# A last scan stage with one transposition per piece, a guessed inverse for a second piece, a residual on ScalarE, and matmuls whose product nobody reads

## What was changed

In the experts' head three and four matmuls whose product nobody reads go into TensorE's queue, before and after the transposition of the second group's rows; fourteen more follow the first group's projection in the last block. For pieces 0 and 1 TensorE transposes the rows once, into one bank, right behind the first chunk's second product; VectorE adds the two tables, from PSUM into SBUF, and ScalarE takes the exponentials in place. Piece 1 loses its reciprocal and gets the guess and the Newton step, which stand behind the feed-forward's update and the moments of the layernorm. The residual leaves TensorE: ScalarE's scaled rows are now `x + gate * layernorm(x)`, by a factor `1 + gate * rstd` and an offset `-gate * mean * rstd`, and VectorE's update adds the gated output bank to them. The router's logits are read in place without a copy, and the experts' hidden rows are formed for two batches at once.

```diff
@@ -1414,7 +1414,9 @@
...
         shared_first(2, 0)
+        m.keep_warm(pe, 1, 3)
         xt.tensor(pe, 1, lambda j: m.xn_all[:, G + j, :])
+        m.keep_warm(pe, 1, 4)
         pe.wait_ge(xt.lo_ready, xt.lo_at(2))
@@ -1803,30 +1805,39 @@
...
-    def tensor_tables(self, pe, n, start):
+    def tensor_tables(self, pe, n):
         m = self.m
...
         for kind, bank in enumerate(self.banks(n)):
-            mm = pe.matmul(bank[:, :], m.ident, self.table[:, kind, n % KC, :].unsqueeze(1).broadcast_to((P, G, P)), start=start, stop=not start, skip_group_check=True)
-            if not start:
-                mm.then_inc(self.raw, 1)
-
-    def tensor_exponents(self, pe, n, start):
+            pe.matmul(bank[:, :], m.ident, self.table[:, kind, n % KC, :].unsqueeze(1).broadcast_to((P, G, P)), start=True, stop=False, skip_group_check=True)
+
+    def tensor_exponents(self, pe, n):
         m = self.m
...
         pe.wait_ge(m.rows[g], self.norm.rows_at(G))
-        if n == 1:
-            pe.wait_ge(self.exps, 2)
         for bank in self.banks(n):
             for j in range(G):
-                mm = pe.matmul(bank[:, j * P:(j + 1) * P], m.xn_all[:, G * g + j, c * P:(c + 1) * P], m.ident, start=start and j == 0, stop=not start and j == G - 1, skip_group_check=True)
-            if not start:
-                mm.then_inc(self.raw, 1)
+                mm = pe.matmul(bank[:, j * P:(j + 1) * P], m.xn_all[:, G * g + j, c * P:(c + 1) * P], m.ident, start=False, stop=j == G - 1, skip_group_check=True)
+            mm.then_inc(self.raw, 1)
+
+    def tensor_rows(self, pe, n):
+        m = self.m
+        pe.wait_ge(m.rows[0], self.norm.rows_at(G))
+        pe.wait_ge(self.edges, 3 + n)
+        for j in range(G):
+            mm = pe.transpose(self.banks(n)[n][:, j * P:(j + 1) * P], m.xn_all[:, j, n * P:(n + 1) * P], m.ident)
+        mm.then_inc(self.edges, 1)
+
+    def vector_exponents(self, dve, n):
+        dve.wait_ge(self.edges, 4 + n)
+        dve.wait_ge(self.tables, 1)
+        for kind, into in enumerate((self.here(self.z[n]), self.e[n])):
+            dve.tensor_tensor(into, in_blocks(self.banks(n)[n][:, :], G), self.table[:, kind, n, :].unsqueeze(1).broadcast_to((P, G, P)), ALU.add).then_inc(self.raw, 1)
...
             act.wait_ge(self.raw, 2 * n + kind + 1)
-            act.activation(into, in_blocks(self.banks(n)[kind][:, :], G), ACT.Exp).then_inc(self.exps, 1)
+            act.activation(into, into if n < KC else in_blocks(self.banks(n)[kind][:, :], G), ACT.Exp).then_inc(self.exps, 1)
@@ -1867,12 +1878,12 @@
...
         act.activation(self.guess[n % 2], self.e[n], ACT.Ln, scale=math.exp(-self.MIDDLE)).then_inc(self.guess_ready, 1)
-        act.wait_ge(self.guess_ready, 2 * n - 3)
+        act.wait_ge(self.guess_ready, 2 * n - 1)
         act.activation(self.guess[n % 2], self.guess[n % 2], ACT.Exp, bias=self.minus_middle[:, 0:1], scale=-1.0).then_inc(self.guess_ready, 1)
...
         m = self.m
-        dve.wait_ge(self.guess_ready, 2 * n - 2)
+        dve.wait_ge(self.guess_ready, 2 * n)
         m.wait_steps(dve)
@@ -1913,8 +1924,8 @@
...
         m.used["f"] = L3F_ARENA
-        self.proj = per_group([P, G, ER + E])
-        self.logits = per_group([P, G, 2 * E])
+        self.proj = per_group([P, G, ER + 2 * E])
+        self.logits = [proj[:, :, ER:ER + 2 * E] for proj in self.proj]
         self.top = per_group([P, G, 8])
@@ -1929,6 +1940,8 @@
...
         self.offset = [m.sb(f"l3f_offset{g}", [P, G]) for g in range(NG)]
+        self.gain = [m.sb(f"l3f_gain{g}", [P, G]) for g in range(NG)]
+        self.minus_gate = m.sb("l3f_minus_gate", [P, 1])
         self.loaded, self.raw, self.xt_ready, self.pads = s("loaded"), s("raw"), s("xt"), s("pads")
@@ -1964,6 +1977,7 @@
...
     def vector_center(self, dve):
+        self.m.step(dve.tensor_scalar(self.minus_gate[:, :], self.gate, -1.0, None, ALU.mult))
         dve.wait_ge(self.centered, 1)
@@ -1997,25 +2011,24 @@
...
         for j in (2 * q, 2 * q + 1):
-            act.activation(self.proj[g][:, j, :], self.proj_bank(g, j), ACT.Copy, scale=m.group_rstd[g][:, j:j + 1]).then_inc(self.proj_ready, 1)
+            act.activation(self.proj[g][:, j, 0:self.ER + self.E], self.proj_bank(g, j), ACT.Copy, scale=m.group_rstd[g][:, j:j + 1]).then_inc(self.proj_ready, 1)
...
         dve.wait_ge(m.group_rstd_ready[g], self.norm.turn + 1)
-        dve.scalar_tensor_tensor(self.offset[g][:, :], m.group_mv[g][:, :, 0], -1.0, m.group_rstd[g][:, :], ALU.mult, ALU.mult).then_inc(self.offsets, 1)
+        dve.tensor_scalar(self.gain[g][:, :], m.group_rstd[g][:, :], self.gate, 1.0, ALU.mult, ALU.add).then_inc(self.offsets, 1)
+        dve.scalar_tensor_tensor(self.offset[g][:, :], m.group_mv[g][:, :, 0], self.minus_gate[:, 0:1], m.group_rstd[g][:, :], ALU.mult, ALU.mult).then_inc(self.offsets, 1)
...
         m = self.m
-        act.wait_ge(self.offsets, g + 1)
+        act.wait_ge(self.offsets, 2 * g + 2)
         for j in range(G):
-            act.activation(m.xn_all[:, G * g + j, :], m.X[:, G * g + j, :], ACT.Identity, bias=self.offset[g][:, j:j + 1], scale=m.group_rstd[g][:, j:j + 1]).then_inc(m.rows[g], 1)
+            act.activation(m.xn_all[:, G * g + j, :], m.X[:, G * g + j, :], ACT.Identity, bias=self.offset[g][:, j:j + 1], scale=self.gain[g][:, j:j + 1]).then_inc(m.rows[g], 1)
...
         dve.wait_ge(self.pads, 2 * NG)
-        m.step(dve.tensor_copy(self.logits[g][:, :, 0:E], self.proj[g][:, :, ER:ER + E]))
-        m.wait_steps(dve)
         for j in range(G):
@@ -2043,10 +2056,11 @@
...
         m.wait_steps(dve)
-        for j in range(G):
-            spread = self.weight[g][:, j, :].unsqueeze(2).broadcast_to((P, E, R))
-            down = self.proj[g][:, j, 0:ER].rearrange("p (e r) -> p e r", e=E)
-            dve.tensor_tensor(self.hidden[g][:, j, :].rearrange("p (e r) -> p e r", e=E), down, spread, ALU.mult).then_inc(self.hidden_ready, 1)
+        for q in range(G // 2):
+            two = slice(2 * q, 2 * q + 2)
+            spread = self.weight[g][:, two, :].unsqueeze(3).broadcast_to((P, 2, E, R))
+            down = self.proj[g][:, two, 0:ER].rearrange("p j (e r) -> p j e r", e=E)
+            dve.tensor_tensor(self.hidden[g][:, two, :].rearrange("p j (e r) -> p j e r", e=E), down, spread, ALU.mult).then_inc(self.hidden_ready, 2)
@@ -2060,24 +2074,18 @@
...
-    def tensor_residual(self, pe, g, free, count):
-        m = self.m
-        pe.wait_ge(free, count)
-        pe.wait_ge(m.rows[g], self.norm.rows_at(G))
-        for j in range(G):
-            pe.matmul(self.half(self.out_bank(g), j, D), m.ident, m.xn_all[:, G * g + j, :], start=j % 2 == 0, stop=False, skip_group_check=True)
-
     def tensor_out(self, pe, g):
...
             pe.wait_ge(self.turned_ready, G * g + j + 1)
-            pe.matmul(self.half(self.out_bank(g), j, D), self.hidden_t[g][:, j, :], self.up[:, :], start=False, stop=True, skip_group_check=True).then_inc(self.out_ready, 1)
+            pe.matmul(self.half(self.out_bank(g), j, D), self.hidden_t[g][:, j, :], self.up[:, :], start=j % 2 == 0, stop=True, skip_group_check=True).then_inc(self.out_ready, 1)
...
             dve.wait_ge(self.out_ready, G * g + 2 * q + 2)
-            dve.scalar_tensor_tensor(m.X[:, two, :], in_blocks(m.bank[self.out_bank(g) + q][:, :], 2), self.gate, m.X[:, two, :], ALU.mult, ALU.add).then_inc(m.done[g], 2)
+            dve.wait_ge(m.rows[g], self.norm.rows_at(G))
+            dve.scalar_tensor_tensor(m.X[:, two, :], in_blocks(m.bank[self.out_bank(g) + q][:, :], 2), self.gate, m.xn_all[:, two, :], ALU.mult, ALU.add).then_inc(m.done[g], 2)
@@ -2184,6 +2192,8 @@
...
         sc.scalar_set(act)
+        act.wait_ge(ff.used, CHUNKS + 3)
+        sc.scalar_guess(act, 1)
         sc.scalar_exps(act, 2)
@@ -2250,6 +2260,8 @@
...
         ff.vector_front(dve, k + 1)
+        sc.vector_exponents(dve, 0)
+        sc.vector_exponents(dve, 1)
         sc.vector_q(dve, 0)
@@ -2261,12 +2273,10 @@
...
         sc.vector_sums(dve, 1)
-        sc.vector_inverse(dve, 1, slice(0, G // 2))
         ff.vector_front(dve, k + 5)
-        sc.vector_inverse(dve, 1, slice(G // 2, G))
-        sc.vector_quotient(dve, 1)
         ff.update(dve, 1)
         sc.norm.moments(dve, 1)
+        sc.vector_refined(dve, 1)
         sc.update(dve, 0)
@@ -2332,12 +2342,10 @@
...
         ff.second(pe, k)
-        sc.tensor_exponents(pe, 0, True)
-        sc.tensor_tables(pe, 0, False)
+        for n in range(KC):
+            sc.tensor_rows(pe, n)
         ff.first(pe, k + 2)
         ff.second(pe, k + 1)
-        sc.tensor_exponents(pe, 1, True)
-        sc.tensor_tables(pe, 1, False)
         ff.first(pe, k + 3)
@@ -2348,15 +2356,15 @@
...
         for n in range(KC, 2 * KC):
-            sc.tensor_tables(pe, n, True)
+            sc.tensor_tables(pe, n)
         for n in range(KC, 2 * KC):
-            sc.tensor_exponents(pe, n, False)
+            sc.tensor_exponents(pe, n)
         for q in range(G // 2):
...
```

(4 more changed lines are left out.)

## What the kernel has to compute

```python
def _L1_ffn_ref(u, shared_w1, ...):        # block 4
    h = relu(einsum('td,ndf->ntf', flat, shared_w1) + shared_b1[:, None, :])
    out = flat + einsum('ntf,nfd->td', h, shared_w2) + shared_b2.sum(0)
    scores = sigmoid(flat @ centroids.T) + bias
    ...                                    # 16 routed experts, the best 4 of each row

def _wkv(w, u, k, v):                      # block 7, k = layernorm(x), v = ctx
    def step(carry, kv_t):
        p, q, o = carry
        kt, vt = kv_t
        no = maximum(o, u + kt)
        A = exp(o - no)
        E = exp(u + kt - no)
        y = (A * p + E * vt) / (A * q + E)
        no2 = maximum(w + o, kt)
        A2 = exp(w + o - no2)
        E2 = exp(kt - no2)
        return ((A2 * p + E2 * vt, A2 * q + E2, no2), y)

def _L3_ffn_ref(x, router_w, experts_down, experts_up):   # block 8
    logits = einsum('bsd,ed->bse', x, router_w)
    w, idx = top_k(logits, 2)
    w = softmax(w, axis=-1)
    w_full = sum(one_hot(idx, 8) * w[..., None], axis=2)
    h = einsum('bsd,edr->bser', x, experts_down)
    return x + einsum('bser,bse,erd->bsd', h, w_full, experts_up)

x = x + tanh(g_xattn[3]) * _L3_xattn_ref(..., _layernorm(x), ctx)
x = x + tanh(g_ffn[3]) * _L3_ffn_ref(_layernorm(x), ...)
```

## Where the time went without the edit

| what | value |
|---|---|
| time before, median of 3 | 461.93 us (460.38 to 465.78) |
| profiled execution, its own time / span | 463.08 us / 461.3 us |
| busy: TensorE, VectorE, ScalarE, GpSimd | 89%, 71%, 47%, 32% |
| chain that ended last | TensorE 44%, VectorE 33%, ScalarE 8%, issue 8% |
| granted TensorE clock, 165 to 170 us, 172 to 178 us | 1.00, 0.50 |
| granted TensorE clock, 388 to 434 us, 434 to 437 us, 437 to 446 us | 1.00, 0.58, 0.50 |
| granted TensorE clock, 446 to 450 us, 450 to 461 us | 0.73, 1.00 |
| VectorE busy, 400 to 416 us, 416 to 428 us | 14.99 of 16, 11.67 of 12 us |
| TensorE idle from the fourth block's first matmuls to the next, at 168 and at 170 us | 1.42 us, 2.01 us |

### Its profile

The page is one execution under the profiler, slowest core; times in us unless marked ns, Lnnn a source line. Parts: engine busy times, 40 slices in busy tenths (PEclk is TensorE's granted clock), DMA queues, the critical chain, the costliest instruction groups (busy, mean ns, idle before and its releaser), DMA issues.

```text
span 461.3 us, 7215 instructions
## 1 busy us (share of the span) xinstructions
PE 409.4 (89%) x2642; PEld 312.6 (68%) x2642; DVE 329.1 (71%) x696; ACT 218.7 (47%) x372; POOL 149.5 (32%) x147
## 2 busy tenths in 40 slices
PE   3999779989998969999999998998898898997685
PEld 1556567655554547877999987987786677784564
DVE  1745779977898975257677687667666486799985
ACT  1562113367776634345666646664643432331723
POOL 0161032655774011134444454665624000001000
PEclk9999999999999997999999999999998998999859
DMA  7920000031130100012333532324100000000002
GB/s 236 359 93 14 0 1 1 2 93 48 49 96 23 70 1 23 25 50 73 106 93 91 165 100 70 88 84 129 56 7 0 0 1 1 0 1 0 1 1 92
DMA packets 16099, 27.01 MB, mean 59 GB/s; under 512 B 2432, under 2 KB 7104, under 8 KB 16064
## 3 DMA queue, kind: packets, MB, share of 16 engines
q1 hardware_dynamic: 16064, 26.55, 18.8%
HBM read 25.43 MB, written 1.05 MB: 57 GB/s over the span
## 4 chain that ended last, share of the span: by engine, by line
PE 44%; DVE 33%; issue 8%; ACT 8%; DMA 3%; POOL 2%; SPq 1%; DVEq 0%; ACTq 0%; POOLq 0%
PE banks L1102 7%; PE banks L1104 6%; PE banks L1103 6%; DVE arena_f L1345 5%; PE banks L464 3%; PE banks L485 3%; PE banks L1027 3%; DVE arena_f L878 3%; PE banks L1681 3%; ACT arena_r L1292 2%; DVE xn_all L1090 2%; DVE stats L193 2%; DVE group_stats L1074 2%; DMA arena_r<-arena_r 1%; DVE arena_f L887 1%
## 5 line engine op out<-in xcount | busy, mean ns | idle before, releaser
L1222 POOL TENSOR_TENSOR arena_r<-arena_f,arena_r 128x512 fp32r<-128x512 f32 x47 | 63.6, 1353 | 95.4 <-ACT arena_r L1240 95.3
L1102 PE MATMUL banks<-xt_hi,arena_r 128*128 128x512 f32 x148 | 64.9, 439 | 6.2 <-DVE xt_lo L259 2.7
L1348 DVE TENSOR_TENSOR arena_r<-arena_f,arena_r 128x512 fp32r<-128x512 f32 x44 | 46.5, 1056 | 33.5 <-ACT arena_r L1292 33.5
L1102 PE MATMUL banks<-arena_r 128*128 128x256 f32 x200 | 57.4, 287 | 6.2 <-DVE arena_r L1348 5.3
L1104 PE MATMUL banks<-xt_hi,arena_r 128*128 128x512 f32 x148 | 60.1, 406 | 0.0
L1103 PE MATMUL banks<-xt_lo,arena_r 128*128 128x512 f32 x148 | 60.0, 406 | 0.0
L1104 PE MATMUL banks<-arena_r 128*128 128x256 f32 x200 | 56.5, 282 | 0.0
L1103 PE MATMUL banks<-arena_r 128*128 128x256 f32 x200 | 56.4, 282 | 0.0
L1345 DVE TENSOR_TENSOR arena_f<-arena_f 128x512 f32<-128x512 f32 x44 | 38.3, 870 | 16.7 <-ACT arena_f L1287 16.7
L1102 PEld LDWEIGHTS banks<-arena_r 128*128 128x128 f32 x200 | 38.0, 190 | 11.0 <-DVE arena_r L1348 8.3
L1292 ACT ACTIVATE arena_r<-arena_f 128x512 fp32r<-128x512 f32 x44 | 27.6, 626 | 37.1 <-DVE arena_f L1345 37.1
(11 more groups left out here) (254 smaller groups left out, 792.9 us busy)
## 6 DMA issues: line engine op xcount, KB each, us to landing
arena_f<-in_l1f_w SPq DMA_DIRECT2D x47, 256.0 KB, 2.6
arena_f<-in_l1a_k SPq DMA_DIRECT2D x8, 512.0 KB, 3.6
arena_f<-in_l2f_w SPq DMA_DIRECT2D x6, 384.0 KB, 3.3
CT<-in_ctx_t SPq DMA_DIRECT2D x2, 512.0 KB, 5.8
X<-in_x SPq DMA_DIRECT2D x2, 512.0 KB, 8.3
CN<-in_ctx SPq DMA_DIRECT2D x1, 1024.0 KB, 12.5
out_x<-X SPq DMA_DIRECT2D x4, 256.0 KB, 2.2
arena_f<-in_l0a_w SPq DMA_DIRECT2D x1, 768.0 KB, 9.4
```

The source lines that it names most:

```text
L1102: pe.matmul(out, ll, rh, start=start, stop=False, skip_group_check=True)
L1222: pool.tensor_tensor(self.w_lo[load % self.PARTS][:, :], self.w[load % self.WRING][:, :], f(self.w_hi[load % self.PARTS][:, :]), ALU.subtr ...
L1348: dve.tensor_tensor(self.quarter(self.h_lo, i), self.quarter(self.gated, i), f(self.quarter(self.h_hi, i)), ALU.subtract).then_inc(self.h_ ...
```

## Measured

The kernel needs nearly the same time, 0.49% less.

| | before | changed |
|---|---|---|
| median of 20 runs | 462.79 us (459.67 to 465.78) | 459.66 us (458.19 to 464.00) |
| ratio to the kernel before, 95% interval | | 0.9951 (0.9930 to 0.9971) |
| profiled execution, time / span | 463.08 / 461.3 us | 458.19 / 456.4 us |

The kernel is 0.5% faster, 2.3 us of 461.93. Ratios compare the fast runs of both kernels, so they are not quotients of the medians shown, and one of them, that of the scan's part with its gap filled, leaves out two of twelve executions (465.49 and 465.64 us). The changed kernel's profiled execution is the shortest of its 20 (their mean granted clocks run from 0.989, in the shortest, to 0.974, in the longest), and the trace before has a mean clock of 0.970, so the two traces lie 4.9 us apart in span where the ratio gives 2.3.

The account below looks back on a forecast made before the run. Three limits: TensorE's half clock, then ScalarE and VectorE, in the head; VectorE in the scan; the residual on TensorE at the end. 1.6 + 2.2 + 0.8 - 0.8 = 3.8 us less, 458.1 us, range 455.3 to 461.0.

Parts of the forecast that it names:

- The largest chance, 0.55: Whole kernel: time within 1% of before, chance 0.55; faster by over 1% had 0.40, slower 0.05.
- The head: Experts' head, TensorE at 172 to 178 us: unread products hold the clock; of some 3 us about 1.6 arrive.
- The scan: Scan's first group: VectorE becomes the limit, second group's exponents start no sooner; 0 to 2 us lost, 0.8 likely.
- the term of 0.8 us lost: Scan's first group: likely loss of 0.8 us, range 0 to 2; four idle microseconds may drop TensorE's clock.
- where the turn starts: TensorE's transposition of the scan's result, behind VectorE's Newton step: at about 420.7 us, not 419.4.
- The end: Last block: without TensorE's residual, hidden-row copies follow ScalarE's scaling at once, 2.2 us; dropped copy and held clock 0.8 more.
- 0.8 us more from a dropped copy and a held clock: Last block: dropped copy and clock held by fourteen products through last turn and projection, 0.2 to 1.2 us, 0.8 summed.
- The doubt that the prediction had of them: Last block: the clock held by the fourteen products is doubtful, since some 3 us of idling follow them.

## Afterwards

### Why the prediction was right in direction and too large

The main cause of the measured 0.5%: two parts of the change gain about 4 us between them, and the third, the scan's, gives nearly half of it back, because it leaves TensorE idle for 4.8 us and the granted clock falls to its lower level ahead of work that others wait for. Each part made alone in the kernel before: the unread matmuls in the experts' head 0.9973 (1.25 us less), the last block's edits 0.9942 (2.7 us less), the scan's edits 1.0038 (1.8 us more). Their sum is 2.2 us less, the change's ratio of 0.9951 is 2.3 us less; each of these has an interval of about 1 us to either side, so that they agree this closely is in part luck. The prediction had 1.6, 3.0 and 0.8 us lost, 3.8 us in all, and put the time at 458.1 us where 459.66 was measured. Of the 1.6 us by which the parts fall short of that sum, the scan makes 1.0. The largest chance, 0.55, stood on a change within 1%; the time moved by 0.5%, with an interval that lies clear of no change.

**The head.** It was said that TensorE would keep its clock between 172 and 178 us and that about half of the 3 us won there would get past ScalarE and VectorE. The granted clock went from 0.50 to 1.00, and the way from the second group's transposed rows to the first operation on the scores from 9.82 to 8.42 us: 1.40 us. With these matmuls alone the ratio gives 1.25 us (0.1 to 2.4). The mechanism held, the size was 0.2 to 0.35 us too large.

**The scan.** This is the step that failed: the term of 0.8 us lost, which measured 1.8. The prediction saw that VectorE would become the limit, that the feed-forward would end sooner, that the Newton step would stand ahead of TensorE's transposition of the scan's result (its turn), and that the tables queue behind that turn. It wrote that four idle microseconds "may" drop the clock and charged 0.8 us for the whole part. The wait was 4.8 us, and in both traces that have it the clock was at its lower level when the turn ran, with turn and tables at 1.97 and 4.43 us in the changed kernel and 1.97 and 5.69 us with the scan's edits alone, where 1.09 and 3.60 us are their times at the full clock. Without the drop the part would have gained: with ten unread matmuls in that gap, and nothing else, the scan's part alone turned from 1.0038 to 0.9958. The way from the low part of the second group's transposed rows, in the feed-forward, to the scan's first VectorE operation on that group went from 47.14 to 44.21 us, below the 45.17 us of the old scan at the full clock. The work moved to VectorE was no loss, then: at a held clock the part shortens that way by 1.0 us.

The error of size has a plain form. The prediction compared where the turn starts (1.3 us later by its count; 0.65 us by the traces, from the same transposed rows at a held clock), added a small sum for a possible drop, and did not work out the drop from rows it had: the stretch behind the gap is turn and tables, 4.7 us at the full clock, and the kernel before showed at 172 to 178 us the matmuls behind a gap of 2 us at half clock. What ran at half clock cost 1.7 us of that way in the changed kernel and 2.9 us with the scan's edits alone.

**The end.** It was said that without the residual on TensorE the last copies of hidden rows would follow ScalarE's scaling at once, 2.2 us, with 0.8 us more from a dropped copy and a held clock. The copies start 0.42 us behind the scaling's end instead of 2.25 us: 1.83 us, since they now wait for VectorE's weighting and a transposition. All of the last block's edits measured 2.7 us, and 2.4 us without the fourteen matmuls (0.9942 and 0.9947, intervals overlapping): the fourteen gain nothing that can be shown. The doubt that the prediction had of them was in place. TensorE idles 3.06 us behind them, and in the changed kernel the granted clock is 0.58 from 442 to 445 us, under the projection they were to speed up. How much of the 2.7 us is owed to these edits stays open: from the scan's first operation on the second group to the last copies the traces are 1.30 us shorter with the fourteen and 2.58 without, and in both another 1.5 us come off earlier, in the feed-forward and scan of the second group, where no line differs from the kernel before and the clock did not fall this time.

**The clock from one execution to the next.** The changed kernel's executions lie between 458.19 us at a mean clock of 0.989 and 464.00 us at 0.974. The feed-forward's second group shows how little it takes: behind the same wait of 2.11 us the clock fell in the kernel before and in the one with the head's unread matmuls alone (383 to 387 and 381 to 385 us), and did not in the two kernels with the last block's edits alone. The way from there to the scan's first operation on that group, on which these four kernels do not differ, took 46.72 us in the first two and 45.17 and 45.18 us in the others. The Trainium skill says in "TensorE: Matmul & The Clock Gate", Part 1: The HAM clock gate, that the default state is throttled, that activity releases it, and that one kernel meets a different number of slow matmuls from run to run. The traces agree: the same instructions behind the same wait lost 1.5 us or nothing. A sum worked out from one trace holds that trace's drops. Filling the one gap did not end the spread (456.32 to 460.04 us), and which stretches make the longest executions long was not tried.

### What to carry to other kernels

When work is taken from TensorE and the limit passes to another engine, read what TensorE has queued behind its new wait: if that is dense and others wait for it, work out what it costs at half clock (here 1.7 and 2.9 us), and try a few unread matmuls in the wait before judging the change. A bundle's time says little of its parts: here a part that cost 1.8 us stood beside one that gained 2.7 us, and only runs of each alone, and ways measured between two fixed points of the trace, told them apart. Place unread matmuls so that they end close to the work they are for: in these runs ten that ended 0.47 us ahead of it were worth 0.8%, fourteen that ended 3 us ahead were worth nothing that the runs show.

### What the runs showed of the hardware that was not expected

The clock can fall when the idle time is already over. In the kernel before, TensorE waits 2.11 us in the feed-forward's second group, up to 381.89 us; the matmuls behind it run without a pause, at first at the full clock, and the clock falls among them, 1.4 us later by its mean over 383 to 384 us (busy time by engine, TensorE first; the granted clock is the third value from the end):
```profile
382.00:383.00 1.00, 1.00 (x5) 0.82 (x6) 1.00 (x4) 0.00 (x0) 0.00 (x0) 1.00 0.00 0
383.00:384.00 1.00, 1.00 (x5) 0.76 (x4) 0.69 (x6) 0.30 (x1) 0.16 (x1) 0.65 0.00 0
384.00:386.00 2.00, 2.00 (x6) 1.55 (x5) 0.00 (x0) 0.38 (x1) 0.85 (x1) 0.50 0.00 0
```
In the changed kernel the clock still stood at 1.00 through 414 to 417 us, in which TensorE did nothing, and fell as the turn began at 417.17 us (0.59 over 417 to 418 us). With the last block's edits alone TensorE idled 3.08 us up to 440.84 us, and the 1.09 us turn behind it was still at the full clock; the clock fell in the next wait, of 1.02 us (0.65 over 442 to 443 us), and stayed at 0.50 through 444 to 448 us of unbroken work. A short stretch of work at full speed behind a gap is thus no sign that the gap was free.
